# A graph network's first tables: source rows made and stored first, destination rows second

### What does this kernel compute?

```python
def mlp(h, w1, b1, w2, b2):
    return relu(h @ w1 + b1) @ w2 + b2

def conv(h, l):
    x_i = h[dst]
    x_j = h[src]
    m = mlp(jnp.concatenate([x_i, x_j - x_i], axis=1), phi_w1[l], phi_b1[l], phi_w2[l], phi_b2[l])
    agg = jax.ops.segment_sum(m, dst, num_segments=n) / deg
    return mlp(agg, psi_w1[l], psi_b1[l], psi_w2[l], psi_b2[l])

pr = x @ proj_w + proj_b
h = relu(conv(x, 0)) + pr
h = relu(conv(h, 1)) + h
return conv(h, 2)
...
agg = jax.ops.segment_sum(h[idx_j] * Wij, idx_i, num_segments=n_atoms)
```

### What does the change do?

All 26 pairs of B rows are made and stored first, then all 26 pairs of A rows, each through the same four slots and now through four PSUM banks. GpSimd no longer takes part in the A rows: their third part is made by VectorE, and the remainder stays in PSUM. GpSimd's gathers of the first layer wait for the B stores alone; the other engines still wait for both tables. Weight loads that stood between the stores now stand between the A stores.

```diff
             def stored(eng, n):
 
                 if n == 0:
-                    for half in range(2):
-                        for s_store in (s_storeB, s_storeA):
-                            eng.wait_ge(s_store[half], A_EVEN)
-                            eng.wait_ge(s_store[2 + half], CHUNKS * 16 - A_EVEN)
+                    first_stored(eng, s_storeB)
+                    first_stored(eng, s_storeA)
...
-                store_tables(0)
-                store_tables(1)
+                for q in range(PAIRS):
+                    store_first_B(q)
                 sp.wait_ge(s_relw, 2)
...
                 for to, of in loads[0:8]:
                     sp.dma_start(to, of).then_inc(s_w, 16)
-                store_tables(2)
-                store_tables(3)
+                for q in range(0, 6):
+                    store_first_A(q)
...
                 for to, of in loads[8:16]:
                     sp.dma_start(to, of).then_inc(s_w, 16)
-                store_tables(4)
-                store_tables(5)
+                for q in range(6, 12):
+                    store_first_A(q)
                 for to, of in loads[16:]:
                     sp.dma_start(to, of).then_inc(s_w, 16)
...
-                for k in range(6, CHUNKS):
-                    store_tables(k)
+                for q in range(12, PAIRS):
+                    store_first_A(q)
...
-            for k in range(CHUNKS):
-                third_part(k)
             for l in range(LAYERS):
-                stored(pool, l)
+                if l == 0:
+                    first_stored(pool, s_storeB)
+                else:
+                    stored(pool, l)
                 rows_in_out(l, 0)
...
-            for k in range(CHUNKS):
-                two_parts(k)
+            for q in range(PAIRS + 1):
+                if q < PAIRS:
+                    first_part(q)
+                if q > 0:
+                    second_part(q - 1)
...
             pe.wait_ge(s_first, 64)
+            for q in range(PAIRS):
+                if q * 2 * P == EARLY:
+                    pe.wait_ge(s_xT, 16)
+                if q >= 4:
+                    pe.wait_ge(s_bev, q - 3)
+                first_table(q, 1, s_tpB)
             pe.wait_ge(s_w1, 1)
-            for k in range(CHUNKS):
-                if k * CHUNK == EARLY:
-                    pe.wait_ge(s_xT, 16)
-                tables(k)
+            for q in range(PAIRS):
+                if q < 4:
+                    pe.wait_ge(s_bev, PAIRS)
+                else:
+                    pe.wait_ge(s_lo, q - 3)
+                first_table(q, 0, s_tpA)
...
+            def first_third(q):
+                dve.wait_ge(s_am, q + 1)
+                dve.tensor_tensor(out=A3_slot(q)[:, :, 2, :], in0=table_rows_p(q), in1=A3_slot(q)[:, :, 1, :],
+                                  op=ALU.subtract).then_inc(s_lo, 1)
...
-            for k in range(CHUNKS):
-                split_tables(k)
+            for q in range(PAIRS):
+                first_B(q)
+            for q in range(PAIRS + 1):
+                if q < PAIRS:
+                    first_remainder(q)
+                if q > 0:
+                    first_third(q - 1)
             outside_windows()
```

More of the change, by code:

```diff
@@ L165, in build @@
         node_i = inv[:, GROUP - 1:GROUP].bitcast(I32)
-        Ar = M[:, :, 2 * H:4 * H].rearrange("p s (t f) -> p s t f", t=2)
         node_w = sb("node_w", [P, 5 * H // 2 + 6 * D])
@@ L180, in build, with B_slot, A3_slot @@
         Bst0 = G[:, 2:4, :].rearrange("p u (s t f) -> p (u s) t f", s=2, t=2)
[L182 to L186, removed]
+        def B_slot(q):
+            return Bst0[:, q % 4, :, :]
+        def A3_slot(q):
+            return A3st0[:, q % 4, :, :, :]
         far_B = G[:, 0, 0:H]
@@ L255, in build @@
         PT = ps("PT", [P, 2, 512])
-        tab_bank = [PO, PT]
         z_p, u_p, v_p = PX[:, 2, 0:D], PX[:, 2, D:3 * D], PX[:, 2, 3 * D:4 * D]
@@ L308, in build @@
         s_x1_pad = sem("padding_rows_zeroed")
-        s_tp = sem("table_product")
+        s_tpB, s_tpA = sem("B_table_product"), sem("A_table_product")
         s_bev = sem("B_rows_copied")
@@ L319, in build, with slot_stored, first_stored @@
         s_storeA = [sem(f"A_rows_stored{i}") for i in range(4)]
[L320 to L325, removed]
+        def slot_stored(eng, s_store, q):
+            if q >= 4:
+                eng.wait_ge(s_store[q % 4], q // 4 * 16)
+        def first_stored(eng, s_store):
+            for slot in range(4):
+                eng.wait_ge(s_store[slot], len(range(slot, PAIRS, 4)) * 16)
         def stored(eng, n):
             if n == 0:
-                for half in range(2):
-                    for s_store in (s_storeB, s_storeA):
-                        eng.wait_ge(s_store[half], A_EVEN)
-                        eng.wait_ge(s_store[2 + half], CHUNKS * 16 - A_EVEN)
+                first_stored(eng, s_storeB)
+                first_stored(eng, s_storeA)
             else:
@@ L398, in build @@
         EARLY = 2 * CHUNK
-        table_part = lambda half, part: tab_bank[half][:, part, :].rearrange("p (t f) -> p t f", t=2)
+        table_bank = lambda q: (PO, PT)[q // 2 % 2][:, q % 2, :]
+        table_rows_p = lambda q: table_bank(q).rearrange("p (t f) -> p t f", t=2)
+        PAIRS = 2 * CHUNKS
         block = ctx.enter_context(nc.Block())
@@ L435, in _, with store_first_B, store_first_A @@
             assert len(loads) == N_W
[L437 to L450, removed]
+            def store_first_B(q):
+                sp.wait_ge(s_bev, q + 1)
+                sp.dma_start(B_d[0][q * 2 * P:(q + 1) * 2 * P, :].rearrange("(t p) f -> p t f", p=P),
+                             B_slot(q)).then_inc(s_storeB[q % 4], 16)
+            def store_first_A(q):
+                sp.wait_ge(s_am, q + 1)
+                sp.wait_ge(s_lo, q + 1)
+                sp.dma_start(A3_d[0][q * 2 * P * 3:(q + 1) * 2 * P * 3, :].rearrange("(t p c) f -> p t (c f)", p=P, c=3),
+                             A3_slot(q).rearrange("p t c f -> p t (c f)")).then_inc(s_storeA[q % 4], 16)
             def store_B_rows(l, t):
@@ L695, in _ @@
             piece = 3 * NPAD // (2 * CHUNKS)
[L697 to L704, removed]
+            for q in range(PAIRS):
+                pool.memset(agg_flat[:, q * piece:(q + 1) * piece], 0.0).then_inc(s_zero, 1)
             def rows_in_out(l, i):
@@ L774, in _, with first_part, second_part @@
             act.preload_act_table_set("natural_log_exp_and_others")
[L776 to L785, removed]
+            def first_part(q):
+                act.wait_ge(s_tpA, q + 1)
+                slot_stored(act, s_storeA, q)
+                act.activation(A3_slot(q)[:, :, 0, :], table_rows_p(q), ACT.Copy).then_inc(s_at, 1)
+            def second_part(q):
+                act.wait_ge(s_ar, q + 1)
+                act.activation(A3_slot(q)[:, :, 1, :], table_rows_p(q), ACT.Copy).then_inc(s_am, 1)
             def zero_sums(l, t):
@@ L1036, in _, with first_table @@
             last.then_inc(s_relT, 1)
[L1038 to L1050, removed]
+            def first_table(q, part, s_done):
+                for t in range(2):
+                    mm = pe.matmul(table_bank(q)[:, t * H:(t + 1) * H], hT[:, (2 * q + t) * P:(2 * q + t + 1) * P],
+                                   w1[:, 0, part * H:(part + 1) * H], start=True, stop=True)
+                mm.then_inc(s_done, 1)
             def sum_messages(l, c, s, u4):
@@ L1225, in _ @@
             pe.wait_ge(s_first, 64)
-            pe.wait_ge(s_w1, 1)
-            for k in range(CHUNKS):
-                if k * CHUNK == EARLY:
-                    pe.wait_ge(s_xT, 16)
-                tables(k)
+            for q in range(PAIRS):
+                if q * 2 * P == EARLY:
+                    pe.wait_ge(s_xT, 16)
+                if q >= 4:
+                    pe.wait_ge(s_bev, q - 3)
+                first_table(q, 1, s_tpB)
+            pe.wait_ge(s_w1, 1)
+            for q in range(PAIRS):
[4 more added lines that the diff above has]
+                first_table(q, 0, s_tpA)
             pe.wait_ge(s_os, 5)
@@ L1235, in _ @@
             pe.wait_ge(s_w1, 2)
-            pe.wait_ge(s_bev, 2 * CHUNKS)
-            pe.wait_ge(s_am, 2 * CHUNKS)
+            pe.wait_ge(s_lo, PAIRS)
             for l in range(LAYERS):
@@ L1521, in far_filter_rows, with first_B, first_remainder @@
                         tile(t)
[L1523 to L1535, removed]
+            def first_B(q):
+                dve.wait_ge(s_tpB, q + 1)
+                slot_stored(dve, s_storeB, q)
+                dve.tensor_tensor(out=B_slot(q), in0=table_rows_p(q), in1=b1_bc[:, 0:1, :].to_broadcast([P, 2, H]),
+                                  op=ALU.add).then_inc(s_bev, 1)
+            def first_remainder(q):
+                dve.wait_ge(s_at, q + 1)
+                dve.tensor_tensor(out=table_rows_p(q), in0=table_rows_p(q), in1=A3_slot(q)[:, :, 0, :],
```

(5 more changed lines are left out.)

### What does the profiler show before the change?

The page is one execution under the profiler, slowest core; times in us unless marked ns, Lnnn a source line. Parts: engine busy times, 40 slices in busy tenths (PEclk is TensorE's granted clock), DMA queues, the critical chain, the costliest instruction groups (busy, mean ns, idle before and its releaser), DMA issues. The chain is left out here.

```text
span 4601.0 us, 99818 instructions
## 1 busy us (share of the span) xinstructions
PE 3392.1 (74%) x23396; PEld 2824.9 (61%) x23396; DVE 2842.7 (62%) x7938; ACT 1637.0 (36%) x2837; POOL 3239.3 (70%) x3402
## 2 busy tenths in 40 slices
PE   6677677776677777777667767767689888888876
PEld 5666666665566666666566666666555566666654
DVE  5677665565466666666445555555444577777776
ACT  3232232322123323323223333232265565655513
POOL 6777777776677777777577777777567777777720
PEclk8899989999799989989788888888765699999999
DMA  8777777776577777777455555555333566666663
GB/s 260 168 188 184 183 187 185 187 185 164 142 180 183 186 185 184 185 185 183 126 147 152 151 150 152 152 149 153 111 94 91 135 170 166 171 172 167 170 159 98
DMA packets 730807, 752.43 MB, mean 164 GB/s; under 512 B 124399, under 2 KB 632328, under 8 KB 730590
## 3 DMA queue, kind: packets, MB, share of 16 engines
q0 software_dynamic: 146432, 382.32, 30.0%
q1 hardware_dynamic: 474398, 315.72, 28.5%
q10 hardware_dynamic: 109888, 53.39, 4.1%
HBM read 584.33 MB, written 166.72 MB: 163 GB/s over the span
## 5 line engine op out<-in xcount | busy, mean ns | idle before, releaser
L722 POOL DMA_INDIRECT G<-B_table,idx x2496 | 2381.5, 954 | 835.7 <-issue 736.4
L1060 PE MATMUL PO<-hot,M 128*128 128x126 f32 x9984 | 1458.9, 307 | 105.5 <-ACT M L887 104.0
L1060 PEld LDWEIGHTS PO<-hot,M 128*128 128x128 f32 x9984 | 1381.1, 222 | 195.6 <-ACT M L887 136.0
L887 ACT ACTIVATE M<-M 128x1024 f32<-128x1024 f32 x624 | 659.6, 1057 | 1925.1 <-DVE M L1730 1921.9
L1730 DVE TENSOR_TENSOR M<-PX,G 128x1024 f32<-128x1024 f32 x624 | 763.5, 1224 | 934.0 <-DMA G<-B_table,idx 872.6
L725 POOL DMA_INDIRECT sorted_messages<-G,idx x832 | 807.1, 970 | 282.1 <-issue 211.1
L1080 PE MATMUL PX<-A,hotT 126*128 126x256 bf16 x2496 | 420.6, 296 | 393.4 <-DVE M L1730 367.0
L1080 PEld LDWEIGHTS PX<-A,hotT 126*128 126x128 bf16 x2496 | 237.7, 104 | 481.8 <-issue 337.1
L1315 PE MATMUL PT<-M,hT 128*128 128x128 f32 x2496 | 363.7, 292 | 111.6 <-DVE agg L2047 82.5
L1315 PEld LDWEIGHTS PT<-M,hT 128*128 128x128 f32 x2496 | 314.9, 198 | 158.8 <-issue 69.2
L1693 DVE TENSOR_SCALAR hotT<-rel,node_of 126x512 bf16<-126x512 bf16 x834 | 315.7, 379 | 22.6 <-PE PO L1296 13.4
(11 more groups left out here) (216 smaller groups left out, 3665.2 us busy)
## 6 DMA issues: line engine op xcount, KB each, us to landing
rel<-relative_targets SPq DMA_DIRECT2D x834, 126.0 KB
hT<-sorted_messages SPq DMA_DIRECT2D x312, 258.0 KB
sorted_messages<-inv ACTq DMA_DIRECT2D x404, 129.0 KB
G<-B_table,idx POOLq DMA_INDIRECT x2496
A<-A_table SPq DMA_DIRECT2D x624, 63.0 KB
A_table<-node_w SPq DMA_DIRECT2D x98, 192.0 KB
sorted_messages<-G,idx POOLq DMA_INDIRECT x832
B_table<-node_w SPq DMA_DIRECT2D x98, 128.0 KB
```

The source lines that it names most:

```text
L722: pool.indirect_dma_start(out=G[:, u, j * H:(j + 1) * H], out_offset=None, in_=B_d[l][:, :], in_offset=at).then_inc(s_G[u], 16)
L887: act.activation(M[:, u % 2, :], M[:, u % 2, :], ACT.Relu).then_inc(s_M, 1)
L1060: mm = pe.matmul(PO[:, s, h * WIN3:(h + 1) * WIN3].rearrange("p (r w) -> p r w", r=3), M[:, s, j * H + h * P:j * H + (h + 1) * P], hot[:, ...
```

### What were the times without the change?

| what | value |
|---|---|
| time, median of 3 runs | 4604.57 us (4600.62 to 4606.82) |
| profiled execution: time, span | 4602.73 us, 4601.0 us |
| busy share of the span: PE, DVE, ACT, POOL | 74%, 62%, 36%, 70% |
| first table product starts on PE | 11.15 us |
| one 128x512 table operation: ACT, DVE, POOL | 0.58 to 0.63, 0.69, 1.16 us |
| PE, the 8 matmul passes of one pair (A and B) | about 1.9 us |
| DMA busy share in 20 to 40, 40 to 60, 60 to 80 us | 0.97, 0.88, 0.95 |
| issue of one load or store on SyncE | about 0.4 us |
| HBM traffic of gathers (software queue) | 382.32 MB of 752.43 MB |

### What was expected?

GpSimd's gathers were taken to bound the first layer, with VectorE's first add setting when group 4 starts: tables end at about 96, group 4 at 112.5 instead of 104.98, 7 us later, so 4611 us; range 4601 to 4621.

### What happened to the run time?

The edit hardly moved the run time (+0.22%).

| | before | after |
|---|---|---|
| time, median of ten runs | 4604.62 us (4599.07 to 4608.19) | 4615.61 us (4609.56 to 4618.0) |
| ratio to before, 95% interval | | 1.0022 (1.0014 to 1.0031) |
| span of the profiled execution | 4601.0 us | 4615.6 us |
| PE, DVE, ACT, POOL busy | 74%, 62%, 36%, 70% | 74%, 62%, 35%, 69% |

The kernel became 11 us slower by the medians.

The account below looks back on a forecast made before the run.

Parts of the forecast that it names:

- The direction: Whole kernel against before: within 0.2% 0.52, slower 0.38, faster 0.10.
- The point that sets the pace: First layer runs at GpSimd's gather pace, 1.26 us each; four groups gathered early, group 4 waits for VectorE's index copy.
- First products at about 11 us: Start of the B rows: first table products at about 11 us, the x columns at about 17.
- The B rows: B table phase: slot cycle of 0.69 + 0.4 + 3.3 over four slots, 1.1 us a pair, last made at about 41.
- The A rows: A table phase from 41: 26 pairs at 1.7 us, 45 us, plus 3 to start, 7 for loads and gathers; ends about 96.
- The prediction's other case: Loads hide, slots cycle at VectorE's 1.4 us a pair: tables end at 82, group 4 starts 7 us earlier, 4597 us.
- The way from the tables to group 4: After the tables: VectorE's small work 10 us, first add about 106, index copy 6.7 later, group 4 at about 112.5.
- The rest of the kernel shifts with it: After group 4: its start 7 us later, at about 112.5 instead of 104.98, delays everything behind it equally.

### Why was the prediction right in its direction and partly wrong in its reasons?

**The main cause of the 11 us.** The change took the third parts of the A rows from GpSimd, and with them the waits that kept its 26 zeroing memsets apart. They now run as one block from 4.07 to 21.80 us, and VectorE's first cast, which needs 0.60 us alone, is held for 16.52 us by it. All table work hangs on that cast, since TensorE's first product needs its result and the table products stand behind that product in TensorE's program: the first table product starts at 27.42 instead of 11.15 us. With one wait added that spaces the memsets out, and nothing else (the paced kernel below), the cast took 0.60 us, the product started at 11.11, and the kernel took 4601.45 us beside 4606.98 for the kernel before: ratio 0.9983 (0.9974 to 0.9993) where the change alone has 1.0022. The kernel before with 26 memsets more at that place took 4622.72 us beside 4608.34. The order of the stores is not what made the kernel slower. Of the 19.8 us by which group 4's gathers start late, 16.5 went with the spacing of the memsets; the other 3.3 are left to the rest of the change.

**The direction: right, the chances not settled.** The prediction gave 0.52 to a time within 0.2% of before and 0.38 to a slower one. The measured ratio is 1.0022 (1.0014 to 1.0031): the kernel is slower beyond the noise, but on which side of 0.2% it lies is not settled.

**The point that sets the pace: right.** The prediction said that GpSimd paces the first layer, that four groups can be gathered early, and that group 4 then has to wait for the indices that VectorE copies after the add of group 1. The trace shows it: gathers done by 77.5, then 47.26 us of waiting for that copy, group 4 at 124.78 against 104.98. From there to the first scatter of the last stage it is 3245.1 us against 3243.4 before, so the 19.8 us are passed on whole.

**"First products at about 11 us": wrong, and the step that failed.** It took the start from the kernel before, as if nothing ahead of the tables changed. The first product came at 27.42. The change itself held the cause: a loop of memset, wait and subtraction became a loop of memsets alone. The prediction's sum has no term for memsets on an engine that has nothing else to do.

**The B rows: mis-sized on the safe side.** Forecast were 30 us from the first product to the last B row (11 to 41), at 1.1 us a pair. Measured were 27.4 to 54.0, 26.6 us. The forecast 30 held a wait until 17 for the columns of x, the input of the table products; with the late start they had landed, and in the paced kernel the wait ended at 16.77, as forecast. The 1.1 us came from four staging slots with a landing time of 3.3 us. B stores alone landed in 2.2, and for most of the phase VectorE's operations came 0.86 us apart, each after 0.17 us of waiting for TensorE: the products set the pace there, not the slots.

**The A rows: the length right, its parts not.** Forecast were 55 us (45 of slot cycles, 3 to start, 7 for weight loads and gathers); measured were 54.0 to 108.06, 54 us. The parts differ: the last 14 A stores were issued in 20.6 us, 1.5 us each instead of 1.7, and the bursts of weight loads cost more. Two were forecast, at some 3 us each; three came, and ScalarE waited 4.16, 5.07 and 4.38 us for an A store behind them. The early gathers' share is about 3 us: with the gathers of the paced kernel held until both tables were stored, the tables ended at 88.53 instead of 91.55. The prediction's other case, that the loads hide and the tables end at 82 (41 + 3 + 26 x 1.4 is 80), did not come.

**The way from the tables to group 4: right.** Forecast were 10 us to the first add and 6.7 more to the index copy; measured were 9.4 (108.06 to 117.45) and 6.3 (to the copy at 123.77). In all, group 4 was forecast for 112.5. Without the block of memsets it started at 108.27, with it at 124.78.

**"The rest of the kernel shifts with it": wrong by 7 us, the other way.** The last stage's scatters took 958 instead of 969 ns, and from the first to the last it was 1054.7 instead of 1062.0 us. With 26 subtractions put back on GpSimd in the paced kernel they took 969 ns again. So group 4 was 12 us later than forecast and 7 us came back at the end: that is why 4615.61 lies near 4611 all the same. The forecast time holds two errors that cancel in large part; that it came so close is luck, and no proof of its terms.

**What the order is worth by itself.** With the memsets spaced out, group 4 starts 3.3 us later than before: from the first product to the last third part the table phase is 11.5 us longer (80.4 against 69.0, where before GpSimd made the last third part until 80.13), 3.0 of them the early gathers' cost; and the head start of four groups takes 8.1 off the way from there to group 4 (16.7 against 24.9). Letting the gathers wait for both tables brought that way back to 25.2 us and cost the paced kernel 7.4 us. The net gain of 5.5 us of the paced kernel is about the cheaper scatters (9.4 us shorter from first to last in its profile) less these 3.3 us.

### What carries over to other kernels?

When work is taken off an engine, look at what the rest of its program then does and when: a wait may have been the only thing that kept cheap operations apart, and an engine that has no part in the main work can still hold another one. Clear large buffers piece by piece, in step with the work, and not in one run beside an operation that everything waits for. A head start is worth only as much as the next wait in line lets through: here four groups came early and the fifth needed an index copy that making the B rows first did not bring forward.

### What did the runs show of the hardware that was not expected?

- A 128x848 cast on VectorE with its one input and its output in SBUF took 16.52 us beside back-to-back memsets of GpSimd (0.68 us each) and ended 0.46 us after the last; alone it took 0.60. In the kernel before with an added block it took 16.70, and again ended 0.46 us after the last. By these rows most of its 0.60 us lay behind the block: it was next to stopped for some 23 memsets in a row (16.06 us at 0.68 each), and not only for the one that was running. This is an estimate from 0.46 of 0.60.
- The kernel before already has a milder form. VectorE's first two operations after the tables there, with their equals in the changed kernel, where GpSimd was idle:

```profile
76.92 2.21 DVE L1419 TENSOR_SCALAR inv<-dst_f 128x848 f32<-128x848 f32 x1
79.16 1.87 DVE L1421 SCALAR_TENSOR_TENSOR inv<-dst_f,inv 128x848 f32<-128x848 f32 x1
```

```profile
107.97 0.59 DVE L1412 TENSOR_SCALAR inv<-dst_f 128x848 f32<-128x848 f32 x1
108.60 1.04 DVE L1414 SCALAR_TENSOR_TENSOR inv<-dst_f,inv 128x848 f32<-128x848 f32 x1
```

Beside the first, GpSimd ran a subtraction and right behind it a memset, until 78.67; then came a wait in its program and a second subtraction. The comparison ended at 79.13, 0.46 us after the memset, and the second subtraction took 1.51 us instead of 1.16. In the kernel before with the added block the GpSimd operation behind the block's wait was slowed as well (1.08 instead of 0.73 us). So in these rows VectorE got its turn where GpSimd's program had a wait, and not between operations that followed each other without one. That the wait is the reason is likely, but not tested apart.
- VectorE's additions with one input from PSUM were not touched: they took 0.69 us each beside the paced memsets, and 0.69 in the changed kernel, where the memsets were over. GpSimd, then VectorE, in the paced kernel:

```profile
14.71 2.46 POOL L696 MEMSET agg<- 128x768 f32 x3 [0.15 <-DVE G L1520]
```

```profile
14.82 0.69 DVE L1520 TENSOR_TENSOR G<-PT,b_bc 128x512 f32<-128x512 f32 x1 [0.17 <-PE PT L1035]
15.68 0.69 DVE L1520 TENSOR_TENSOR G<-PT,b_bc 128x512 f32<-128x512 f32 x1 [0.17 <-PE PT L1035]
```

- The Trainium skill, "GPSIMD Engine Reference", section "1. Specifications", says that GpSimd shares its SBUF interfaces with VectorE, with "contention with DVE instructions in a 2-port perf mode or with two SBUF inputs". The trace agrees for the operation with two SBUF inputs (1.87 us beside a subtraction, 1.04 alone) and for the additions with only one (0.69 either way); that the cast and the comparison are of the first kind, no run here shows. How far it goes, 0.60 to 16.52 us, the runs here show.
- A scatter of GpSimd cost 969 ns in the three kernels in which it also ran 26 subtractions ahead of the layers, and 958 ns in the three in which it did not; the gathers cost 946 ns (median) in all six. Over 832 scatters this is 9.2 us. Which of the two, the subtractions or the length of GpSimd's program, makes the difference stays open. Length alone is the less likely one: 26 memsets more left the kernel before at 969, and 26 waits more left the changed kernel at 958.
